# Another order of TensorE's work and other counts of zero matmuls in four stages of an eight-stage kernel

## The chip, the cores and the metric

The kernel runs on the 8 cores of one Trainium2 chip. Each core computes 2 of the 16 sequences of 256 tokens, by the same program, and the cores exchange nothing. The metric is the device time of a whole run in microseconds (us), which is that of the slowest core. Half of a core's tokens, one sequence, is called a half here; s = 0 and s = 1 name the two.

## The reference, cut to what matters

Four layers, each an attention and a feed-forward part, with a layer norm after each residual sum. The change touches the first attention, the second layer's attention, the last attention and the last feed-forward part.

```python
def _L0_attn_ref(x, Wq, bq, Wdown, bdown, Wup, bup, Wout, bout):
    q = x @ Wq + bq
    kv = (x @ Wdown + bdown) @ Wup + bup
    ...
    q, k = apply_rope(q), apply_rope(k)
    att = softmax(einsum('bthd,btgd->bthg', q, k) / sqrt(Dh))   # between the heads of one token
    out = einsum('bthg,btgd->bthd', att, v)
    return out.reshape(B, T, D) @ Wout + bout
...
def _L3_attn_ref(x, Wq, bq, Wk, bk, Wv, bv, Wo, bo):            # a window of 3 tokens
    ...
    return y @ Wo.T + bo
def _L3_ffn_ref(x, w_gate, w_up, w_down):                        # fp4_linear rounds both operands to 4 bits
    h = silu(fp4_linear(x, w_gate)) * fp4_linear(x, w_up)
    return fp4_linear(h, w_down)
x = layernorm(x + _L0_attn_ref(x, ...)); x = layernorm(x + _L0_ffn_ref(x, ...))
...                                                              # layers 1 and 2
x = layernorm(x + _L3_attn_ref(x, ...)); x = layernorm(x + _L3_ffn_ref(x, ...))
```

## The kernel before, in words

The program is eight blocks, the stages, one after the other; `Program.run` gives each engine its instruction list and ends the stage with a barrier of all engines. In the profile the stages begin, on its slowest core, near 0 (first attention, `head_attention`), 57 (its feed-forward part, `mixture`), 103 (second attention, `latent_attention`), 219, 298, 387, 469 (last attention, `window_attention`) and 494 us (last feed-forward part, `fp4_mlp`), and the last ends at 533.6. Each stage keeps X, the 512 tokens of the core, in SBUF, and ends with the class `Tail` for each half: the residual X is added into PSUM by a matmul with the identity (`pe_residual`, L86), statistics and norm follow on VectorE (L221 to L230, L96), with the reciprocal root on GpSimd (L107); where the next stage wants X transposed, TensorE turns it (L116), ScalarE takes its high part (L111) and VectorE its low part (L102).

The order of the work is written out by hand: every engine runs its list in order, and semaphores join the lists. A product in fp32 precision is three matmuls of rounded parts (`mm3`, L60 to L62). `keep_running(bank, n)` (L211) issues n matmuls of zeros whose results nobody reads.

First stage. TensorE projects latents (L425 to L431), then for each half queries, keys and, later, values (`raised`); VectorE multiplies by the rope tables (L540, L542), GpSimd adds (L370), TensorE turns queries and keys to token order (L451), ScalarE copies the keys (L394). There are four blocks of 128 tokens, two to a half. For each, VectorE multiplies queries by keys, 2048 wide (L552, L557; the fourth is GpSimd's, L374); for blocks 0, 1 and 3 TensorE sums the products with the identity (`sum_scores`, L471, 8 matmuls of 2 instructions each), for block 2 VectorE does. VectorE's `shift` takes the maximum off (L570, L571), ScalarE the exponential (L402), VectorE multiplies by the values (`pv_products`, L581, L585), TensorE sums for blocks 0 and 2 (`blend`, L478), VectorE normalises (L600). `project` turns the result (L485), adds residual (L86) and bias (L492) and multiplies by Wout (L495) after ScalarE's copy (L407). ScalarE waits in L386 for `tables_loaded`, which two DMAs (biases `vec` and tables `cs`) raise.

Second attention. VectorE norms X and hands `xn` (L1537) to TensorE, which meanwhile runs zeros and then turns it (L1361). Afterwards a pipeline of steps c follows, in which TensorE projects (L1381), VectorE multiplies by tables (L1560), GpSimd adds, ScalarE takes the high part, and TensorE forms scores for the maxima (`maximum`, L1408).

Last attention. Projections, products, sums over heads (L1973, L1975), 26 zeros, sums of exponentials turned (L1981), their inverses turned back (L1987), then residual (L86) and bias (L1993) of both halves, and last the product with Wo (L1997), which waits for `on` (L2036).

Last feed-forward part. X is coded to 4 bits (`code`, L2095 to L2117) half by half, turned (L2250), copied (L2219) and multiplied by gate and up weights (`gate_up`, L2256, two blocks of tokens t per half); ScalarE applies Silu (L2223), VectorE multiplies (h, L2310), and after all four products codes h half by half; ScalarE gives Abs and Sign for it (L2083, L2084). TensorE turns the coded h (L2276), adds the residual and multiplies by the down weights (L2282). Before it waits for the coded h of each half it runs 55 and 16 zeros.

## Time and profile before

| what | us |
|---|---|
| median of 3 runs | 537.15 (536.3 to 537.74) |
| the profiled execution | 535.38 |
| its span on the slowest core, core 6 | 533.57 |
| its spans over the 8 cores | 530.6 to 533.6 |
| TensorE / VectorE / ScalarE / GpSimd busy, of that span | 448.8 / 402.3 / 239.6 / 211.8 |

The busy times are means over stages with different limits, and so say little of any one of them. A stage is read in the timeline instead: which instruction started late, and after whom. In the rows further down a bracket [1.32 <-PE bank L495] says that the engine sat idle for 1.32 us and that TensorE's line 495 ended it. PEclk is TensorE's granted clock: 1.00 stands for 2.4 GHz, 0.50 for 1.2 GHz, and a value between is the mean of a stretch.

### The profile page before, as it was taken

How to read it: one execution, taken by the hardware profiler on the slowest of the kernel's cores; microseconds unless marked ns; L12 is line 12 of the kernel's file. 1: busy time of each engine (PE TensorE's matmuls, PEld its weight loads, DVE VectorE, ACT ScalarE, POOL GpSimd, SP SyncE). 2: the span in 40 equal slices, each digit the busy share in tenths (PEclk: the TensorE clock that was granted, in tenths of full speed). 3: DMA queues.
4: the chain of work that ended last, by engine and by line, in shares of the span. 5: the costliest groups of instructions: out<-in, count | busy, mean ns of one | idle time of the engine just before them, and what ended most of it. 6: DMA issues, size and time to landing. Idle time of an engine off the chain costs nothing. (4 is left out here: it accounts for less than half of the span.)

```text
span 533.6 us, 6884 instructions; the slowest of 8 cores (530.6 to 533.6 us)
## 1 busy us (share of the span) xinstructions
PE 448.8 (84%) x2310; PEld 325.7 (61%) x2310; DVE 402.3 (75%) x775; ACT 239.6 (45%) x418; POOL 211.8 (40%) x197
## 2 busy tenths in 40 slices
PE   8978889878999999799999647887788797976774
PEld 6756556667988998577777312222466574754463
DVE  4796488667777642597887759999689999875695
ACT  2440645035344425377774385555066653240430
POOL 2872114325444324134553236777213463231131
PEclk8788699999999999799999857999989998995598
DMA  6820200130000000233400500000032200000000
GB/s 152 220 94 2 79 1 1 37 88 0 1 1 1 2 1 21 80 92 105 131 0 1 140 0 0 1 0 1 0 124 79 94 11 0 1 1 1 0 2 20
DMA packets 10875, 21.14 MB, mean 40 GB/s; under 512 B 3060, under 2 KB 5720, under 8 KB 10776
## 3 DMA queue, kind: packets, MB, share of 16 engines
q1 hardware_dynamic: 10376, 18.72, 11.9%
q0 software_dynamic: 320, 1.84, 1.5%
q8 instruction: 18, 0.29, 0.3%
q10 hardware_dynamic: 144, 0.15, 0.1%
q14 instruction: 17, 0.14, 0.1%
HBM read 20.44 MB, written 0.26 MB: 39 GB/s over the span
## 5 line engine op out<-in xcount | busy, mean ns | idle before, releaser
L1101 DVE TENSOR_TENSOR f_hl<-bank,f_hh 128x512 fp32r<-128x512 f32 x92 | 63.0, 689 | 3.1 <-ACT f_hh L847 0.6
L792 POOL TENSOR_TENSOR f_w_l<-f_w_in,f_w_h 128x1024 fp32r<-128x1024 f32 (+1 forms) x19 | 41.6, 2188 | 47.1 <-ACT f_w_h L818 47.1
L805 POOL TENSOR_TENSOR f_acc<-f_acc,f_tmp 128x512 f32<-128x512 f32 x20 | 25.8, 1288 | 68.2 <-DVE f_tmp L1053 68.2
L1092 DVE CAST f_hh<-bank 128x512 fp32r<-128x512 f32 x69 | 47.4, 687 | 6.9 <-PE bank L62 4.6
L211 PE MATMUL bank<-still 128*128 128x256 bf16 x370 | 49.0, 290 | 3.2 <-PEq L205 2.1
L1696 POOL TENSOR_TENSOR m_hc<-m_h,m_cs 128x512 f32<-128x512 f32 x32 | 40.6, 1269 | 24.6 <-DVE m_h L1854 24.6
L60 PE MATMUL bank<-f_hh,f_w_h 128*128 128x512 f32 x92 | 41.4, 449 | 8.3 <-DVE f_hl L1101 8.3
L1778 PE MATMUL bank<-m_hc,idF 128*128 128x512 f32 x64 | 37.1, 669 | 10.1 <-POOL m_hc L1696 10.0
L211 PEld LDWEIGHTS bank<-still 128*128 128x128 bf16 x370 | 38.0, 104 | 11.0 <-issue 3.6
L838 ACT ACTIVATE bank<-bank 128x512 f32<-128x512 f32 x52 | 30.3, 584 | 31.0 <-PE bank L62 30.9
L1281 POOL TENSOR_TENSOR a_up_in<-a_up_in 128x256 f32<-128x256 f32 x32 | 23.0, 729 | 49.2 <-DVE a_up_in L1560 49.0
L1854 DVE TENSOR_TENSOR_SCAN m_h<-bank,m_dbu 128x512 f32<-128x512 f32 x32 | 38.9, 1218 | 0.0
L62 PE MATMUL bank<-f_hl,f_w_h 128*128 128x512 f32 x92 | 37.0, 403 | 0.0
L61 PE MATMUL bank<-f_hh,f_w_l 128*128 128x512 f32 x92 | 36.7, 399 | 0.0
L838 ACT ACTIVATE bank<-bank,f_b 128x512 f32<-128x512 f32 x40 | 26.4, 659 | 15.9 <-PE bank L62 14.8
L1734 ACT ACTIVATE bank<-m_delta,m_a 128x510 f32<-128x510 f32 x32 | 22.1, 690 | 23.5 <-DVE m_h L1854 23.2
L1449 PE MATMUL bank<-a_va,a_pt 128*128 128x65 f32 x256 | 30.9, 275 | 0.0
L1449 PEld LDWEIGHTS bank<-a_va,a_pt 128*128 128x128 f32 x256 | 29.8, 192 | 0.9
L1306 ACT ACTIVATE a_pt<-bank 128x512 f32<-128x512 f32 x32 | 18.7, 595 | 24.9 <-PE bank L1434 24.9
L60 PEld LDWEIGHTS bank<-f_hh,f_w_h 128*128 128x128 f32 x92 | 17.6, 191 | 19.5 <-DVE f_hl L1101 11.6
L1778 PEld LDWEIGHTS bank<-m_hc,idF 128*128 128x128 f32 x64 | 10.0, 195 | 30.6 <-POOL m_hc L1696 30.2
L1571 DVE TENSOR_REDUCE a_negm<-bank 128x2 f32<-128x512 f32 x32 | 22.1, 690 | 6.7 <-PE bank L1408 6.3
(382 smaller groups left out, 1161.1 us busy)
## 6 DMA issues: line engine op xcount, KB each, us to landing
f_w_in<-in_f_w SPq DMA_DIRECT2D x19, 512.0 KB, 4.0
a_up_in<-in_a_up SPq DMA_DIRECT2D x5, 512.0 KB, 10.4
f_w_in<-in_f_w SPq DMA_DIRECT2D x8, 256.0 KB, 5.0
m_sel<-in_m_sel POOLq DMA_DIRECT2D x1, 1024.0 KB, 8.7
f_sel<-in_f_sel POOLq DMA_DIRECT2D x3, 256.0 KB, 8.1
f_w_in<-in_f_w SPq DMA_DIRECT2D x1, 576.0 KB, 3.6
a_cs<-in_a_cs SPq DMA_DIRECT2D x2, 256.0 KB, 8.2
a_wout<-in_a_wout SPq DMA_DIRECT2D x1, 512.0 KB, 11.8
```

Of the source, the lines that this page charges most:

```text
L60: nc.tensor.matmul(out, wh, xh, start=start, stop=False)
L61: nc.tensor.matmul(out, wl, xh, start=False, stop=False)
L62: return nc.tensor.matmul(out, wh, xl, start=False, stop=stop)
L211: self.nc.tensor.matmul(bank[:, 0:T], self.still[:, 0:P], self.still[:], start=True, stop=True)
L792: pool.tensor_tensor(w_l[:, e % WR, :], w_in[:, e % RAW, :], w_h[:, e % WR, :].bitcast(F32), ALU.subtract).then_inc(w_low, 1)
L838: act.activation(hidden, hidden, act_fn, bias=b1[:, k:k + 1] if biases else 0.0).then_inc(h_act, 1)
L1092: v.tensor_copy(hh[:, k % HR, :], hidden).then_inc(h_high, 1)
L1101: v.tensor_tensor(hl[:, k % HR, :], hidden, hh[:, k % HR, :].bitcast(F32), ALU.subtract).then_inc(h_split, 1)
L1449: m = nc.tensor.matmul(out, pt[:, n % NP, k * T + t * P:k * T + (t + 1) * P], va[:, k, h, :], start=(k == 0), stop=(k == KC - 1))
L1696: pool.tensor_tensor(hc[:, q % RC, :], h[:, q % RH, :], cs[:, n % 2, :], ALU.mult).then_inc(hc_done, 1)
L1778: nc.tensor.matmul(ps[bY[k]][:], self.idF[:], hc[:, q % RC, :], start=(n == 0), stop=(n == NST - 1)).then_inc(sum_done, 1)
L1854: v.tensor_tensor_scan(h[:, q % RH, :], dA[q % RA], dbu[:, q % RD, :], 0.0, ALU.mult, ALU.add).then_inc(h_done, 1)
```

## The change

It moves work within TensorE's, VectorE's and ScalarE's lists and changes counts of zeros; what is computed stays the same. First stage: the queries of both halves come before the keys of either, the values before the turns; the 12 zeros before the sums go; the semaphore of the two tables is split in two; in `project` the residual comes first, as soon as one block of the half is normalised; `project(1)` comes before the turn of the first half's result; zeros 14, 16, 6 become 18, 20, 9; VectorE's `pv_products(3)` comes before the first half's statistics. Second attention: zeros 44 and 8 become 32 and 11, and 6 are added in steps 1 and 2. Last attention: residuals and biases move up behind the score sums, 26 zeros become 24, 30 are added at the end. Last part: 10 zeros ahead of the first turn; both gate and up products of a half together; Sign and Abs of the first half ahead of the second half's Silu; each half multiplied and coded before the next; the residual ahead of the zeros, 55 and 16 of which become 50 and 40.

```diff
@@ -284,18 +284,18 @@
         vec, cs = sb("vec", [P, 6]), sb("cs", [P, 2 * T])
-        w_loaded, up_loaded, tables_loaded, loaded = (sem("weights_loaded"), sem("raising_loaded"), sem("tables_loaded"),
-                                                      sem("constants_loaded"))
+        w_loaded, up_loaded, vec_loaded, cs_loaded, loaded = (sem("weights_loaded"), sem("raising_loaded"), sem("biases_loaded"),
+                                                              sem("tables_loaded"), sem("constants_loaded"))
         w_high, w_low, up_high, up_low = sem("weights_high"), sem("weights_low"), sem("raising_high"), sem("raising_low")
...
             sp.dma_start(up_in[:], I["a0_up"]).then_inc(up_loaded, 16)
-            for dst, src in ((vec, "a0_vec"), (cs, "a0_cs")):
-                sp.dma_start(dst[:], I[src]).then_inc(tables_loaded, 16)
+            sp.dma_start(vec[:], I["a0_vec"]).then_inc(vec_loaded, 16)
+            sp.dma_start(cs[:], I["a0_cs"]).then_inc(cs_loaded, 16)
             for dst, src in ((wout, "a0_wout"), (bout, "a0_bout"), (one_row, "one_row")):
...
-        TABLES, LOADED = 16 * 2, 16 * 3
+        LOADED = 16 * 3
@@ -381,7 +381,7 @@
                 load.scalar(act)
-                act.wait_ge(tables_loaded, TABLES)
+                act.wait_ge(vec_loaded, 16)
                 for s in range(S):
@@ -480,15 +480,16 @@
                 def project(s):
+                    if s == 0:
+                        pe.wait_ge(self.x_loaded, 32)
+                        pe.wait_ge(loaded, LOADED)
+                    pe.wait_ge(on_done[s], 1)
+                    tail[s].pe_residual()
                     pe.wait_ge(on_done[s], KC)
...
                     m.then_inc(ont_ps[s], 1)
-                    if s == 0:
-                        pe.wait_ge(self.x_loaded, 32)
-                        pe.wait_ge(loaded, LOADED)
-                    tail[s].pe_residual()
                     nc.tensor.matmul(bD[s][:, 0:T], one_row[:], bout[:], start=False, stop=False)
@@ -498,16 +499,15 @@
                 queries(0)
+                queries(1)
                 pe.wait_ge(up_low, 1)
                 keys(0)
-                queries(1)
                 keys(1)
+                for s in range(S):
+                    raised(s, 2, bB[s][:, T:2 * T]).then_inc(v_ps[s], 1)
                 pe.wait_ge(self.ident_loaded, 16)
...
                 turn_tokens(1)
-                for s in range(S):
-                    raised(s, 2, bB[s][:, T:2 * T]).then_inc(v_ps[s], 1)
-                self.keep_running(vtok_bank, 12)
                 sum_scores(0)
@@ -516,18 +516,18 @@
                 blend(2)
-                self.keep_running(bA[0], 14)
+                self.keep_running(bA[0], 18)
+                project(1)
                 tail[0].pe(pe)
-                project(1)
-                self.keep_running(bA[0], 16)
+                self.keep_running(bA[0], 20)
                 tail[1].pe(pe)
-                self.keep_running(bA[0], 6)
+                self.keep_running(bA[0], 9)
...
                 link = Chain(dve, dchain)
-                dve.wait_ge(tables_loaded, TABLES)
+                dve.wait_ge(vec_loaded, 16)
                 cos, sin = cs[:, 0:T], cs[:, T:2 * T]
@@ -600,6 +600,7 @@
+                dve.wait_ge(cs_loaded, 16)
                 rope(0, 0)
@@ -616,8 +617,8 @@
                 pv_products(2)
+                pv_products(3)
                 tail[0].dve_stats(dve, link)
-                pv_products(3)
                 normalise(3)
@@ -1355,12 +1356,12 @@
                 issued = {"values": 0, "turns": 0}
-                self.keep_running(ps[bMISC], 44)
+                self.keep_running(ps[bMISC], 32)
                 pe.wait_ge(xn_done, 1)
...
                 m.then_inc(xnt_ps, 1)
-                self.keep_running(ps[bMISC], 8)
+                self.keep_running(ps[bMISC], 11)
                 for i in range(S):
@@ -1490,6 +1491,8 @@
                             project(c, r)
+                    if c in (1, 2):
+                        self.keep_running(ps[bST[0]], 6)
                     if 0 <= x < NG:
@@ -1973,7 +1976,11 @@
                     nc.tensor.matmul(bA[s][:, 0:T], heads[:], prod[s][:, 2, :], start=True, stop=True).then_inc(s_ps[s], 1)
-                self.keep_running(bD[0], 26)
+                for s in range(S):
+                    pe.wait_ge(v_kept[s], 1)
+                    tail[s].pe_residual()
+                    nc.tensor.matmul(tail[s].out_ps, one_row[:], bo[:], start=False, stop=False)
+                self.keep_running(bD[0], 24)
                 for s in range(S):
@@ -1989,14 +1996,12 @@
                 for s in range(S):
-                    tail[s].pe_residual()
-                    nc.tensor.matmul(tail[s].out_ps, one_row[:], bo[:], start=False, stop=False)
-                for s in range(S):
                     pe.wait_ge(on_done[s], 1)
...
                     mm.then_inc(tail[s].y_ps, 1)
+                self.keep_running(bC[0], 30)
@@ -2223,15 +2228,19 @@
                 input_turned(0)
-                silu(0, 0)
+                for t in range(KC):
+                    silu(0, t)
                 input_turned(1)
-                silu(0, 1)
-                for t in range(KC):
-                    silu(1, t)
-                for s in range(S):
+
+                def h_sign(s):
                     act.wait_ge(ss_done[s], 1)
...
                     sign(act, s, h[s][:], NH, sign_done)
+
+                h_sign(0)
+                for t in range(KC):
+                    silu(1, t)
+                h_sign(1)
                 for s in range(S):
@@ -2258,24 +2267,25 @@
+                self.keep_running(bank[0][0], 10)
                 turn_input(0)
                 pe.wait_ge(w_kept, 1)
-                gate_up(0, 0)
+                for t in range(KC):
+                    gate_up(0, t)
                 turn_input(1)
-                gate_up(0, 1)
                 for t in range(KC):
...
                     pe.wait_ge(h_done[s], 1)
-                    self.keep_running(bank[s][3], (55, 16)[s])
+                    tail[s].pe_residual()
+                    self.keep_running(bank[s][3], (50, 40)[s])
                     pe.wait_ge(q_done[s], 2)
...
                     m.then_inc(hqt_ps[s], 1)
-                    tail[s].pe_residual()
                     pe.wait_ge(hqt_kept[s], 1)
@@ -2304,12 +2314,14 @@
                     rounded(s, xq[s][:].rearrange("p c d -> p (c d)"), NX).then_inc(q_done[s], 1)
-                for s in range(S):
+                def gated(s):
                     for t in range(KC):
...
                     m.then_inc(h_done[s], 1)
-                for s in range(S):
+
+                for s in range(S):
+                    gated(s)
                     dve.wait_ge(h_done[s], 1)
```

## Rows read from the trace of the kernel before

**Rows 1.** Spans of the cores: us from first to last instruction, mean granted TensorE clock

```profile
core 0: 530.9 us, clock 0.921
...
core 6: 533.6 us, clock 0.906
```

**Rows 2.** Windows of core 6: length, busy PE, PEld, DVE, ACT, POOL, PEclk, DMA, GB/s

```profile
9.50:19.80 10.30, 9.57 (x39) 7.42 (x40) 8.84 (x10) 4.75 (x12) 6.64 (x5) 0.50 0.73 170
118.80:122.20 3.40, 3.31 (x13) 2.59 (x11) 1.63 (x4) 1.30 (x3) 0.73 (x2) 0.50 0.00 0
480.60:493.80 13.20, 9.02 (x28) 6.01 (x27) 6.84 (x25) 0.00 (x0) 1.39 (x2) 0.50 0.00 1
493.80:504.50 10.70, 8.12 (x21) 5.08 (x22) 7.97 (x21) 5.11 (x11) 1.81 (x4) 0.50 0.00 0
```

**Rows 3.** Timeline of core 6, first stage up to the sums: start, busy, instruction

```profile
7.30 0.82 ACT L387 ACTIVATE a_lat_h<-bank,a_vec 32x256 fp32r<-32x256 f32 x2 [1.56 <-DMA a_cs<-in_a_cs]
...
13.58 4.49 DVE L552 TENSOR_TENSOR a_prod<-bank,a_ktok 128x2048 f32<-128x2048 f32 x2 [0.16 <-ACT a_ktok L394]
...
16.90 2.74 PE L211 MATMUL bank<-still 128*128 128x256 bf16 x12
...
19.44 3.79 PE L471 MATMUL bank<-a_prod,idF 128*128 128x256 f32 x16
...
27.16 0.42 DVE L570 TENSOR_REDUCE a_mx<-bank 128x16 f32<-128x256 f32 x1 [2.85 <-PE bank L471]
```

**Rows 4.** Timeline of core 1, the first products, at 2.4 GHz

```profile
11.86 2.29 DVE L552 TENSOR_TENSOR a_prod<-bank,a_ktok 128x2048 f32<-128x2048 f32 x1
```

**Rows 5.** Timeline of core 6, the end of the first stage

```profile
41.77 0.50 DVE L221 BATCH_NORM_STATS2 a_stats<-bank 128x6 f32<-128x128 f32 x2 [1.32 <-PE bank L495]
...
46.01 1.69 PE L211 MATMUL bank<-still 128*128 128x256 bf16 x14
...
49.57 0.44 PE L116 MATMUL bank<-idF,X 128*128 128x128 f32 x2 [1.87 <-DVE X L96]
...
51.97 0.49 DVE L221 BATCH_NORM_STATS2 a_stats<-bank 128x6 f32<-128x128 f32 x2 [2.45 <-PE bank L495]
```

**Rows 6.** Timeline of core 6, the second attention's start

```profile
103.44 4.96 PE L211 MATMUL bank<-still 128*128 128x256 bf16 x44 [2.07 <-PEq L205]
...
106.06 1.12 DVE L1537 TENSOR_SCALAR a_pt<-X,a_mv,a_rs 128x128 f32<-128x128 f32 x4 [1.12 <-POOL a_rs L1270]
...
108.24 0.60 PE L1361 MATMUL bank<-idF,a_pt 128*128 128x128 f32 x4
...
120.57 0.69 DVE L1560 TENSOR_TENSOR a_up_in<-bank,a_cs 128x512 f32<-128x512 f32 x1 [1.57 <-PE bank L1382]
```

**Rows 7.** Timeline of core 6, the end of the last attention

```profile
483.69 1.06 PE L86 MATMUL bank<-X,idF 128*128 128x256 f32 x2
483.77 0.74 DVE L2036 TENSOR_TENSOR a_on<-a_o,bank 128x256 f32<-128x256 f32 x2
...
488.13 2.08 PE L1997 MATMUL bank<-a_wo,a_on 128*128 128x128 f32 x8
489.39 0.50 DVE L221 BATCH_NORM_STATS2 a_stats<-bank 128x6 f32<-128x128 f32 x2 [4.89 <-PE bank L1997]
```

**Rows 8.** Waits of core 6 from 500 to 509 us: total, count, longest

```profile
DVE f_h L2310 <- ACT f_silu L2223: 4.2, 4, 2.4
```

**Rows 9.** Timeline of core 6, the last part

```profile
499.08 1.28 ACT L2223 ACT_TABLE_LOAD   x1
...
506.98 6.17 PE L211 MATMUL bank<-still 128*128 128x256 bf16 x55
...
507.54 0.78 ACT L2083 ACTIVATE f_abs<-f_h 128x704 f32<-128x704 f32 x1
...
508.11 0.88 DVE L2095 TENSOR_REDUCE f_absmax<-f_h 128x44 f32<-128x704 f32 x1
...
516.28 0.88 DVE L2095 TENSOR_REDUCE f_absmax<-f_h 128x44 f32<-128x704 f32 x1
```

## The prediction, made before the changed kernel ran

> **What bounds the kernel now.** I read the spans of the cores first: core 6 is the slowest at 533.57 us, core 0 the quickest at 530.9, with mean clocks of 0.906 and 0.921 [rows 1]. The profiled execution took 535.38 us, its span and 1.8 around it; the median shown is 1.77 above that. The sum is made on core 6 against 535.38, and 1.8 is added back at the end. Then I read windows, because a share of the whole span says nothing here. In four stretches that the change touches TensorE is busy most of the time (9.57 of 10.30 us in the first) and granted 0.50, the 1.2 GHz level [rows 2]. Then the timelines of those stretches, for which engine idles and who ends the wait: VectorE waits for TensorE's sums (2.85), for Wout (1.32 and 2.45), for a projection (1.57), for Wo (4.89), and through ScalarE's Silu for the gate and up products (4.2) [rows 3, 5 to 8]. So in these stretches VectorE carries the work and TensorE, often at half its speed, ends its waits. The change touches those waits; the other four stages keep their code, and I give them 0.
>
> **Part 1, first stage up to the sums.** Both queries now come before the keys, so VectorE's rope finds them ready, and the values come before the turns. On core 6 the products start at 13.58 [rows 3]; on core 1, at 2.4 GHz there, at 11.86 [rows 4]. I take about 11.9. Splitting the semaphore can take away part of ScalarE's 1.56 wait for the tables [rows 3]; that lies inside the same 1.7, since 11.86 is reached without it. VectorE waits for the tables one step later, with only the rope behind it. Two products take 4.49, so the first is there at 14.1. The 12 zeros, 2.74, stood right ahead of the sums at 16.90 and go. A sum of one block takes 3.79, 7.6 if all at 1.2 GHz; two sums and about 0.6 of turned values end at 22.3 or at 29.9, against 27.16 now [rows 3]. What VectorE has to do sets a floor: 27.16, less its wait of 2.85 and the 1.7, is 22.6. On core 6 the level was 0.50 until 19.80 [rows 2], through the 12 zeros; without them I put about half of the two sums, 1.9, at the lower level: 24.2. **-3.0** (ends -4.5 and +2.7).
>
> **Part 2, the end of the first stage.** Moving the fourth block's products ahead of the statistics fills the 1.32 wait [rows 5] with work that VectorE has to do anyway: -1.3. Queued behind it are the statistics, GpSimd's root and the first half's norm, which is not what ends this stage. `project(1)` stood behind the turn of the first half, which waited 1.87 for VectorE's norm at 49.57; VectorE then waited 2.45 until 51.97 for the second half's Wout [rows 5]. Ahead of that turn, and with its residual done while the second block is being normalised, it can be over by about 50.5: -1.3 more. The residual takes its waits for X and constants with it, one normalisation earlier; in none of my rows is either waited for, so 0 (up to 0.3). The zeros become 18, 20 and 9. At 14 in 1.69, 0.12 each [rows 5], four more are 0.5, which the old slack covers only if the turn still has it: I count +0.4. The 20 lie beside the second half's statistics and norm (at twice the price 2 us come out); the last 9 end about 0.1 behind VectorE's last norm. -1.3 -1.3 +0.4: **-2.2**, behind part 1's -3.0, which VectorE carries through. Ends: -2.7 (1.45 for the second term and the zeros hidden), and 0 (zeros at 0.24 eat 2 of it).
>
> **Part 3, second attention.** 44 zeros took 4.96, from 103.44 to past 108; VectorE's norm, four pieces in 1.12 from 106.06, was ready at 107.2, and the turn started at 108.24 [rows 6]. 32 zeros take 3.6 and end at 107.0: -1.0. 11 in place of 8 run while TensorE waits for the high and low parts, 0 (+0.3 if not). Six zeros (0.7) in step 1 stand where VectorE then waits: at 118.80 TensorE is at 0.50 for 3.4 us [rows 2], and VectorE waits 1.57 for a projection at 120.57 [rows 6]. If the zeros keep 2.4 GHz, 3.31 us of matmuls become 1.65, of which VectorE can gain its wait: -1.3; in step 2 the six have nothing to hide behind: +0.3. **-2.0** (ends -2.7 and +0.2).
>
> **Part 4, last attention.** Residual and bias, two matmuls of 0.5 each half plus bias, ran from 483.69, behind the inverses; `on` was ready near 484.5, and Wo came at 488.13, at 1.2 GHz; VectorE's statistics waited 4.89, until 489.39 [rows 7]. With those behind the score sums, beside GpSimd's and ScalarE's work on the exponentials, Wo starts at 484.6 and the statistics at 485.4: 4 us earlier for VectorE, whose work ends the stage. Residual now waits for the values' copy, with 24 zeros and the turn of the sums behind it; 24 zeros (2.7) still end before the sums are there by my count. But 30 zeros now stand behind Wo and the barrier waits for them: 3.3 us at 2.4 GHz, 6.7 at 1.2. TensorE would be done at 488.6 or 492.6, where VectorE ended at 492.8. I take the middle, 490.6: **-2.2** (ends -4.1 and -0.2). The other cores, whose clock was higher here, gain less.
>
> **Part 5, last part.** Both products of the first half come together, so VectorE's first h no longer waits: its four waits are 4.2 [rows 8]. The stage opens at 0.50 [rows 2], with 10 zeros, 1.1, hidden behind the first coding. At 2.4 GHz coding of the first half's h starts at 502.9 instead of 508.11 [rows 9], of which 1.06 comes back as the second half's h: -4.2. At 1.2 GHz `gate_up(0,1)` ends near 504.6, 2.7 behind the first, and of the gain -1.5 is left. 50 zeros at 6.17/55 = 0.112 are 5.6; they start behind the second half's products and the residual, near 506, and so end at 511.6, where the coding, 8.2 from 508.11 to 516.28 [rows 9], would now end at 511.1. The 40 zeros, 4.5, end 0.3 behind the second coding. So +0.5: **-3.7** (ends -4.2 and -1.5).
> Sign and Abs now stand between the Silus. One table load stands at 499.08 (1.28), and Abs follows the last Silu at 507.54 without another [rows 9], so I count 0; at most two loads, 2.6, part of it in ScalarE's waits. The Trainium skill, "ScalarE: Activation LUTs", section "Table sets: the hidden batching unit", says to do all calls of one table set before those of another; by it, if Sign were of another set than Silu, there would be two more loads. The trace speaks against it: Abs and Sign ran behind the last Silu without a load.
>
> **Sum.** -3.0 -2.2 -2.0 -2.2 -3.7 = -13.1 on core 6. Core 0 starts 2.7 lower [rows 1] and gains less in part 4, so it ends about level; the slowest of eight decides, and I keep back 1.6, part of today's 2.7 between them, for a core on which one stretch stays at the lower level: **-11.5**. 535.38 - 11.5 = 523.9, and 1.8 on top is 525.7: 526.0.
>
> **The rivals.**
> *Half of it.* The clock stays at 1.2 GHz in two or three of the five parts: part 1 at 0, part 2 at -1.0, part 4 at -0.2, part 5 at -1.5, part 3 at -2: -4.7 to -6, about 531.5. For it: all four windows stand at 0.50 though TensorE works in them. Against: core 1 ran the same code at 2.4 GHz.
> *It moves nothing.* The lower level holds in all moved stretches: +2.7, 0, -1.0, -0.2, -1.5, sum 0: 537.
> *Slower.* In the last part the zeros hold TensorE past the data. Fifty at 0.224 are 11.2, forty 9.0; the coding covers 8.2 of each, so it decides once a zero costs over 8.2/50 = 0.164. Then the second turn comes near 531 in place of 524.6: +6 instead of -3.7, and as the low level would then hold ahead of it too (+1.5), 543 to 544. Against: the 55 zeros of today ran at 0.112 [rows 9].
> *It holds everywhere.* Good ends of all but part 1: -16 to -18, about 520.
> *Table loads.* Two loads of 1.28 [rows 9] between the Silus, on the path once: +1.3, 527.3; the rule named above is its reason.
>
> **How the numbers follow.** The forecast 0.60, half 0.20, everywhere 0.08, nothing 0.06, slower 0.04, loads 0.02. A measurement of this kernel can tell about 0.3%, 1.6 us, from no change. Faster: 0.90; within: 0.06; slower: 0.04. The range reaches from 521.0 (part 1 and part 4 better by 1.5 and 1.9, the rest near the sum) to 532.5 (the half case and 1 for its spread); it leaves out some 0.15.
>
> **What would show it.** Right: products near 11.9 and the first maxima near 24 in the first stage; no wait over 0.5 of VectorE for Wout; the second attention's turn near 107.2 less what came before, and 1.00 in its steps 1 and 2; statistics of the last attention less than 1 us behind `on`; no wait over 0.6 for Silu, and no second table load. Wrong: windows at 0.50 over the sums or the 30 zeros, the barrier waiting for TensorE after the last attention, or VectorE's coded h waiting for the zeros; a gain in the stages that keep their code.

## The result, and the profile after

The changed kernel took 529.29 us (median of 4 runs, 528.44 to 530.56), the kernel before in the same rounds 536.72; the ratio is 0.9873, with a 95% interval of 0.9826 to 0.9921. Forecast were 526.0, in a range of 521.0 to 532.5, and faster. So the sign and the range held, and the size did not: 7.4 us came where 11.15 were forecast, and 529.3 lies nearer to the 531.5 of the half case than to 526.0. In some executions, whatever the kernel, the cores of one die run at a lower clock throughout and the time is some per cent longer (553.05 us in a run below whose others took 527.0 to 528.9); every figure here is from the others.

The spans of the cores come first again (us, mean granted clock of TensorE):

```profile
core 2: 528.8 us, clock 0.921
...
core 6: 522.3 us, clock 0.933
```

Core 6, on which the sum was made, went from 533.6 [rows 1] to 522.3: 11.3 less, against 13.1 forecast. But the slowest core is now core 2, which stood at 530.6 and gained only 1.8. The mean of the eight spans went from 532.3 to 525.4. Which core is slowest changes from execution to execution: in the four of the changed kernel it was core 2, 0, 5 and 0, and core 6 took 526.3, 524.8 and 526.3 in the other three. A figure of one core therefore belongs to the profiled execution.

The stages, each from its first TensorE instruction to that of the next, as means of the eight cores in the profiled executions (worked out from the timelines), show where it came from:

| stage | before | after | difference | difference on core 6 | forecast, core 6 |
|---|---|---|---|---|---|
| first attention | 56.5 | 52.75 | -3.8 | -6.1 | -5.2 |
| its feed-forward part | 45.5 | 46.2 | +0.7 | 0.0 | 0 |
| second attention | 116.9 | 116.1 | -0.7 | -0.15 | -2.0 |
| three unchanged stages | 249.7 | 249.9 | +0.2 | -1.0 | 0 |
| last attention | 24.0 | 23.2 | -0.8 | -1.5 | -2.2 |
| last feed-forward part | 39.7 | 37.2 | -2.5 | -2.5 | -3.7 |

On the mean every stage that was changed gained, and each less than was forecast for core 6. On core 6 itself the first attention gained more than forecast and the second next to nothing, and 1.0 came from stages that no edit touches. The timelines say why. First stage, core 6 (start, busy, instruction, idle before it and who ended it):

```profile
6.08 0.82 ACT L387 ACTIVATE a_lat_h<-bank,a_vec 32x256 fp32r<-32x256 f32 x2 [1.01 <-PE bank L431]
...
11.16 4.49 DVE L552 TENSOR_TENSOR a_prod<-bank,a_ktok 128x2048 f32<-128x2048 f32 x2 [0.25 <-ACT a_ktok L394]
...
13.51 6.08 PE L471 MATMUL bank<-a_prod,idF 128*128 128x256 f32 x16 [0.61 <-DVE a_prod L552]
...
23.52 0.43 DVE L570 TENSOR_REDUCE a_mx<-bank 128x16 f32<-128x256 f32 x1 [1.64 <-PE bank L471]
```

ScalarE no longer waits for the tables but for TensorE's latents, and the products start at 11.16 instead of 13.58 [rows 3]. Of that 0.65 is luck: ScalarE's first work on X starts at 4.04 instead of 4.69, when X has landed. On the mean of the cores the products start at 11.72 instead of 12.36, since before only cores 6 and 7 started later than 12.3. The first sum, though, takes 6.08 where it took 3.79 [rows 3]. The window over it (columns as in [rows 2]) names the clock:

```profile
13.50:19.60 6.10, 6.09 (x18) 4.90 (x19) 6.07 (x3) 2.81 (x7) 6.01 (x4) 0.60 0.75 258
```

At the end of that stage VectorE's wait of 1.32 ahead of the first statistics [rows 5] is gone, and that of 2.45 ahead of the second has become 1.10 on core 6:

```profile
42.12 0.50 DVE L221 BATCH_NORM_STATS2 a_stats<-bank 128x6 f32<-128x128 f32 x2
...
45.76 0.49 DVE L221 BATCH_NORM_STATS2 a_stats<-bank 128x6 f32<-128x128 f32 x2 [1.10 <-PE bank L496]
```

On the other seven cores it is 2.00 to 2.49 still. On core 0 the second half's sums (L478) ahead of it take 6.61 at a mean clock of 0.55, where they take 4.74 at 0.78 on core 6. In the second attention core 6 starts its turn as forecast, the zeros being 3.65 long; on core 2 the same 32 zeros run at 1.2 GHz for most of their time, take 5.32 and hold the turn 1.4 longer after the norm than on core 6. Five cores open like core 6 and three like core 2; before, the 44 zeros took 4.96 on four cores and 6.63 on the other four:

```profile
97.30 3.65 PE L211 MATMUL bank<-still 128*128 128x256 bf16 x32 [2.07 <-PEq L205]
...
101.08 0.66 PE L1362 MATMUL bank<-idF,a_pt 128*128 128x128 f32 x4
```

```profile
98.64 5.32 PE L211 MATMUL bank<-still 128*128 128x256 bf16 x32 [2.07 <-PEq L205]
...
103.80 0.60 PE L1362 MATMUL bank<-idF,a_pt 128*128 128x128 f32 x4
```

And the low stretch in its first steps did not go. It stands in step 3 on all eight cores, where VectorE waits 2.6 to 3.2 for a projection. Before, it stood there already on seven of the eight, with a wait of 2.97 to 3.34, and of 0.83 to 0.86 in step 2. The 1.57 in step 2 [rows 6] was core 6's alone; its wait in step 3 was 1.94 and is 2.73 now. Core 0 after, with a window, and core 0 before:

```profile
121.32 1.42 DVE L1563 TENSOR_TENSOR a_up_in<-bank,a_cs 128x512 f32<-128x512 f32 x2 [3.23 <-PE bank L1383]
```

```profile
118.10:121.50 3.40, 3.36 (x12) 2.98 (x13) 0.18 (x1) 2.01 (x4) 0.00 (x0) 0.53 0.00 0
```

```profile
125.14 0.69 DVE L1560 TENSOR_TENSOR a_up_in<-bank,a_cs 128x512 f32<-128x512 f32 x1 [2.97 <-PE bank L1382]
```

In the last attention (core 0) statistics follow `on` as forecast, with a wait of 0.83 instead of 4.89 [rows 7]. VectorE's last norm starts at 483.71 and is over at 484.44. The 30 zeros run from 481.63 to 486.00, and the next stage opens at 487.03:

```profile
481.02 0.49 DVE L221 BATCH_NORM_STATS2 a_stats<-bank 128x6 f32<-128x128 f32 x2 [0.83 <-PE bank L2001]
...
481.63 4.37 PE L211 MATMUL bank<-still 128*128 128x256 bf16 x30
...
483.71 0.73 DVE L96 TENSOR_SCALAR X<-bank,a_meanvar,a_rstd 128x128 f32<-128x128 f32 x2 [0.16 <-POOL a_rstd L107]
...
487.03 0.42 DVE L2100 TENSOR_REDUCE f_absmax<-X 128x16 f32<-128x256 f32 x1 [2.59 <-PEq L205]
```

The barrier waits for the zeros, 1.6 us past VectorE's work here and 2.5 on core 3. In the last part (core 0) the 4.2 of waits for Silu [rows 8] are gone. Silu follows Sign without another table load, and the coding of the first half's h starts 8.9 behind the stage's opening, where it started 14.3 behind it on core 6 before (508.11 [rows 9], the stage at 493.85):

```profile
495.93 0.89 DVE L2100 TENSOR_REDUCE f_absmax<-f_h 128x44 f32<-128x704 f32 x1
...
496.69 0.78 ACT L2089 ACTIVATE f_sign<-f_h 128x704 f32<-128x704 f32 x1
...
497.48 0.46 ACT L2228 ACTIVATE f_silu<-bank 128x352 f32<-128x352 f32 x1
...
505.16 0.79 ACT L2088 ACTIVATE f_abs<-f_h 128x704 f32<-128x704 f32 x1 [6.03 <-DVE f_h L2320]
...
506.53 0.58 ACT L2246 ACTIVATE f_hqt<-bank 128x512 f32<-128x512 f32 x1
...
507.44 2.93 PE L2292 MATMUL bank<-f_wd,f_hqt 128*128 128x128 f32 x12 [2.26 <-ACT f_hqt L2247]
...
510.93 4.53 PE L211 MATMUL bank<-still 128*128 128x256 bf16 x40
...
512.46 0.89 DVE L2122 SCALAR_TENSOR_TENSOR f_hq<-f_code,f_signscale 128x704 f32<-128x704 f32 x1
...
515.30 0.82 PE L2287 MATMUL bank<-idF,f_hq 128*128 128x128 f32 x6
```

Read the last three: the coded second half is ready at 513.35, and TensorE turns it at 515.30, because the 40 zeros last until 515.3. They began late, and two things stand ahead of them. The first half was turned by 505.2, but ScalarE, whose list goes in order, first gave Abs and Sign of the second half (505.16 to 506.5) and only then the copy that the down product waits for. And that product took 2.93, at a granted clock of 0.50; the second half's took 1.60 at 1.00. Runs below tell which of the two costs the time.

### The profile page after: what moved, and what is told of

It reads as the page before. It is cut to its first block and busy times, and to the rows that moved or that the text cites. A ratio compares the mean times of both kernels' runs of the same rounds, so it can differ in the third digit from the quotient of the medians.

```text
span 528.8 us, 7004 instructions; the slowest of 8 cores (522.3 to 528.8 us)
## 1 busy us (share of the span) xinstructions
PE 448.7 (85%) x2369; PEld 327.8 (62%) x2369; DVE 404.1 (76%) x775; ACT 239.1 (45%) x418; POOL 211.0 (40%) x197
## 5 line engine op out<-in xcount | busy, mean ns | idle before, releaser
L211 PE MATMUL bank<-still 128*128 128x256 bf16 x429 | 56.8, 291 | 3.2 <-PEq L205 2.1
L211 PEld LDWEIGHTS bank<-still 128*128 128x128 bf16 x429 | 44.4, 105 | 12.1 <-issue 3.5
L1781 PE MATMUL bank<-m_hc,idF 128*128 128x512 f32 x64 | 38.5, 698 | 8.6 <-POOL m_hc L1699 8.5
L1857 DVE TENSOR_TENSOR_SCAN m_h<-bank,m_dbu 128x512 f32<-128x512 f32 x32 | 38.8, 1216 | 0.0
L61 PE MATMUL bank<-f_hh,f_w_l 128*128 128x512 f32 x92 | 37.2, 404 | 0.0
L1737 ACT ACTIVATE bank<-m_delta,m_a 128x510 f32<-128x510 f32 x32 | 22.1, 690 | 24.0 <-DVE m_h L1857 23.7
L60 PEld LDWEIGHTS bank<-f_hh,f_w_h 128*128 128x128 f32 x92 | 18.0, 195 | 19.7 <-DVE f_hl L1102 12.3
L1574 DVE TENSOR_REDUCE a_negm<-bank 128x2 f32<-128x512 f32 x32 | 22.1, 690 | 6.7 <-PE bank L1409 6.2
```

The costliest lines, as they stand in the source:

```text
L60: nc.tensor.matmul(out, wh, xh, start=start, stop=False)
L61: nc.tensor.matmul(out, wl, xh, start=False, stop=False)
L211: self.nc.tensor.matmul(bank[:, 0:T], self.still[:, 0:P], self.still[:], start=True, stop=True)
L1781: nc.tensor.matmul(ps[bY[k]][:], self.idF[:], hc[:, q % RC, :], start=(n == 0), stop=(n == NST - 1)).then_inc(sum_done, 1)
L1857: v.tensor_tensor_scan(h[:, q % RH, :], dA[q % RA], dbu[:, q % RD, :], 0.0, ALU.mult, ALU.add).then_inc(h_done, 1)
```

## The experiments

My theory behind these rows: the new order pays what was forecast wherever the clock holds, and three counts of zeros take part of it back: none ahead of the sums, 30 behind Wo, 40 ahead of the last turn. The rival: those counts buy a clock that the stages behind them need, and what is missing is lost in another way, by the order itself or by waits that moved. Each run below starts from the changed kernel. "Stage" is again the mean of the eight cores in the profiled execution, "mean span" that of the eight spans over a run's executions (two to six; 525.5 for the changed kernel, with a standard error of 0.2). Totals that differ by under 1 us are not told apart here: the level in the stages that no edit touches differs from run to run by as much. Two stages are told apart well: in the runs that leave it alone, and the 12 zeros out, the first attention takes 52.4 to 52.75 and the second 116.0 to 116.3. The last attention takes 21.2 to 23.2 and the last part 36.6 to 37.9 in runs that do not touch them, so there the mean span or the single cores have to bear a difference out.

**The three counts.** Without the 30 zeros:

```diff
-                self.keep_running(bC[0], 30)
```

> The changed kernel without the 30 zeros at the end of the last attention. Theory A: they hold the barrier, since VectorE's last norm ends 1.6 us (core 0) to 2.5 us (core 3) before they do; without them the last attention takes about 21.2 us on every core instead of 22.6 to 23.8, the last part stays at 37.2 because its own 10 zeros keep the clock: the whole 1.5 to 2.5 us shorter than the changed kernel, about 527.3. Rival B: the zeros carry the clock into the last part; without them its opening falls to 1.2 GHz, it goes back to 38.5 to 39.6, and the whole is unchanged or up to 1 us longer, 529 to 530.

Ratio to the kernel before 0.9815 (0.9783 to 0.9847). The last attention takes 21.1, 2.1 less, the last part 37.3, as before; mean span 523.4. On core 1 the last norm starts at 485.74 and the last part opens at 487.52:

```profile
485.74 0.73 DVE L96 TENSOR_SCALAR X<-bank,a_meanvar,a_rstd 128x128 f32<-128x128 f32 x2 [0.15 <-POOL a_rstd L107]
...
487.52 2.15 PE L2252 MATMUL bank<-idF,f_wq 128*128 128x128 f32 x9 [3.64 <-PEq L205]
...
489.46 2.34 PE L211 MATMUL bank<-still 128*128 128x256 bf16 x10
...
491.62 0.69 PE L2258 MATMUL bank<-idF,f_xq 128*128 128x128 f32 x2
```

The rival is right that the opening falls: its turns take 2.15 instead of 1.17, its 10 zeros 2.34 instead of 1.25. But that lies beside the first coding. On seven of the eight cores the stage stays at 37.4 or less; core 0, where gate and up products were still at 1.2 GHz, took 39.2. Theory A.

What the zeros cost goes by the level on which they start. In the changed kernel Wo takes 1.55 to 2.08 on the eight cores, the zeros 4.4 to 5.3, and they end 1.6 to 2.5 past the norm. In a run further down that changes the first stage alone (both edits of its end undone), with the same 30 zeros, Wo took 1.16 and the zeros 3.44 on six cores. There they end 0.3 past the norm, and the last attention takes 20.8:

```profile
480.84 1.16 PE L2000 MATMUL bank<-a_wo,a_on 128*128 128x128 f32 x8 [1.25 <-DVE a_on L2040]
...
481.84 3.44 PE L211 MATMUL bank<-still 128*128 128x256 bf16 x30
...
484.27 0.73 DVE L96 TENSOR_SCALAR X<-bank,a_meanvar,a_rstd 128x128 f32<-128x128 f32 x2 [0.15 <-POOL a_rstd L107]
```

What the level gave there it took behind: on these six cores the gate and up products ran low, and the last part took 38.8 on four of them and 36.8 on two.

```diff
-                    self.keep_running(bank[s][3], (50, 40)[s])
+                    self.keep_running(bank[s][3], (50, 20)[s])
```

> The changed kernel with 20 instead of 40 zeros ahead of the second turn of the coded h in the last part. Theory A: the 40 hold TensorE past its data: the coded half is ready at 513.3 on core 0 and turned at 515.3, so 20 fewer (2.3 us) give back 1.9 us on every core, the last part 35.3 instead of 37.2, the whole about 527.4. Rival B: with fewer zeros the clock falls before the last down products, and these take up to 1.5 us longer, so that 0 to 0.5 is left.

Ratio 0.9834 (0.9803 to 0.9864), last part 35.6, 1.6 less; mean span 523.8. The turn now follows the data (core 0):

```profile
511.09 3.10 PE L211 MATMUL bank<-still 128*128 128x256 bf16 x20
...
513.34 0.89 DVE L2122 SCALAR_TENSOR_TENSOR f_hq<-f_code,f_signscale 128x704 f32<-128x704 f32 x1
...
514.29 0.88 PE L2287 MATMUL bank<-idF,f_hq 128*128 128x128 f32 x6
```

Seven cores take 35.4 or 35.5, 4.3 less than the mean before, which is the good end of part 5. One core stayed at 36.7.

But 40 zeros do not always cost this, and the queue on ScalarE alone does not make them. In the run without the second attention's zeros (below), whose last part is that of the changed kernel, three cores took 35.6 with all 40. There the copy stands behind Abs and Sign as well, but the down product takes 1.60, and the turn comes 0.3 after the data (core 1):

```profile
509.35 1.60 PE L2290 MATMUL bank<-f_wd,f_hqt 128*128 128x128 f32 x12 [2.26 <-ACT f_hqt L2245]
...
511.23 4.53 PE L211 MATMUL bank<-still 128*128 128x256 bf16 x40
...
514.38 0.89 DVE L2120 SCALAR_TENSOR_TENSOR f_hq<-f_code,f_signscale 128x704 f32<-128x704 f32 x1
...
515.60 0.82 PE L2285 MATMUL bank<-idF,f_hq 128*128 128x128 f32 x6
```

On all eight cores of the changed kernel that product takes 2.0 to 2.9 and the turn comes 1.9 or 2.0 after the data. So it is the low level in the first half's down product and behind it that makes 40 too many.

```diff
                 turn_tokens(1)
+                self.keep_running(vtok_bank, 12)
                 sum_scores(0)
```

> The changed kernel with the 12 zeros put back ahead of the sums of the first stage. The first sum takes 6.1 to 6.7 us now, at 1.2 GHz for the most part, behind gaps of 0.45, 0.86 and 1.0 in TensorE's work. Theory A: the zeros fill the last gap, the level is kept more often, and the first stage is 0 to 1.5 us shorter. Rival B, the prediction's: they run at the low level themselves and stand ahead of the sums, so that the third maximum comes 1 to 1.7 us later and the first stage is as much longer.

Ratio 0.9806 (0.9774 to 0.9839), first stage 51.0, 1.7 less; mean span 521.9. This is against the prediction, which counted the 12 zeros as 2.74 to be saved. Core 5, and then core 0:

```profile
12.89 1.47 PE L211 MATMUL bank<-still 128*128 128x256 bf16 x12
14.20 3.65 PE L471 MATMUL bank<-a_prod,idF 128*128 128x256 f32 x16
```

```profile
12.51 2.71 PE L211 MATMUL bank<-still 128*128 128x256 bf16 x12
...
15.06 3.62 PE L471 MATMUL bank<-a_prod,idF 128*128 128x256 f32 x16
```

On core 5 the zeros run at 2.4 GHz; on core 0 and five others at 1.2 for most of their time, and there they delay the sum by 1.3 to 1.7 us. Either way the sum behind them takes 3.6 to 4.0 instead of 5.3 to 6.7. Another 1.8 of the 3.6 came in the two stages behind, which no edit touched: 45.6 instead of 46.2, and 115.0 instead of 116.1. It is not one run's luck alone: the two other runs below that add just these zeros to an unchanged second attention took 115.0 and 115.3 there. In this run VectorE's wait in step 3 is 1.96 on six cores.

**What the order is worth.** The old order at the head of the first stage, with the 12 zeros (the semaphore stays split):

```diff
                 queries(0)
-                queries(1)
                 pe.wait_ge(up_low, 1)
                 keys(0)
+                queries(1)
                 keys(1)
-                for s in range(S):
-                    raised(s, 2, bB[s][:, T:2 * T]).then_inc(v_ps[s], 1)
                 pe.wait_ge(self.ident_loaded, 16)
                 turn_tokens(0)
                 turn_tokens(1)
+                for s in range(S):
+                    raised(s, 2, bB[s][:, T:2 * T]).then_inc(v_ps[s], 1)
+                self.keep_running(vtok_bank, 12)
```

> The changed kernel with the order of the kernel before at the head of the first stage (keys of the first half ahead of the second queries, values behind the turns) and its 12 zeros; the semaphore stays split. Beside the run with the new order and 12 zeros (first product with the values at 24.16 on the mean, stage 51.0) it tells what the new order is worth. Theory A: the order brings the products 0.65 forward, no more; 24.8 to 25.2, stage 51.7 to 52. Rival B: the values behind the turns run at 1.2 GHz ahead of the sums as in the kernel before, 26.5 to 27, stage 53.4 or more.

Ratio 0.9879 (0.9854 to 0.9905). The first product with the values starts at 26.16 on the mean (23.1 to 27.4 over the cores), the stage takes 53.1: beside the run with the new order and the 12 zeros, 2.0 and 2.1 more. Nearer to B than to A. The products start no later (11.57 and 11.72 on the mean), so it is not the queries: on core 0 values and zeros stand between the turns and the sums at 1.2 GHz, and the sums start at 17.65 instead of 15.06:

```profile
13.54 0.58 PE L60 MATMUL bank<-a_lat_h,a_uh 32*128 32x256 f32 x1
...
15.11 2.74 PE L211 MATMUL bank<-still 128*128 128x256 bf16 x12
17.65 4.30 PE L471 MATMUL bank<-a_prod,idF 128*128 128x256 f32 x16
```

Beside the kernel before, whose first product with the values starts at 27.45, this run is 1.3 earlier with the old order and the old zeros. Of the edits that stand ahead of that product only the split semaphore is left in it; no run puts it back alone, so that it brought the 1.3 is not shown. And the mean span, 523.9, is 1.6 below that of the changed kernel: the old order with the zeros is no worse than the new one without them.

The end of the first stage, undone in three ways:

```diff
                 pv_products(2)
-                pv_products(3)
                 tail[0].dve_stats(dve, link)
+                pv_products(3)
```

> The changed kernel with the fourth block's products back behind the first half's statistics (VectorE's list alone). The prediction's part 2: VectorE waits again 1.0 to 1.3 for Wout ahead of the statistics, and the first stage is 1.0 to 1.3 longer, about 53.9 on the mean of the cores. Rival: the statistics are off the path that ends the stage and TensorE now has more to do; 0 to 0.4.

First stage 52.6, as changed (52.75): the rival. Wout comes in time, and VectorE's wait is 0.26 on core 1 and under 0.05 on the others, where it was 0.96 to 1.32 before on all cores but core 1 (1.32 on core 6 [rows 5]):

```profile
37.07 0.50 DVE L221 BATCH_NORM_STATS2 a_stats<-bank 128x6 f32<-128x128 f32 x2 [0.26 <-PE bank L496]
```

```diff
-                    pe.wait_ge(on_done[s], 1)
-                    tail[s].pe_residual()
                     pe.wait_ge(on_done[s], KC)
...
                     m.then_inc(ont_ps[s], 1)
+                    tail[s].pe_residual()
...
-                project(1)
                 tail[0].pe(pe)
+                project(1)
```

> The changed kernel with the second half's projection back behind the turn of the first half's result, and the residual back behind the turn inside it; zeros as changed. The prediction's part 2: VectorE's wait ahead of the second statistics goes from 1.1 to 2.0 back to about 2.5 or more, and the first stage is 1.3 longer, plus up to 0.7 because the 18 zeros now run ahead of a turn with less slack: 54 to 54.7 on the mean. Rival: VectorE's wait in the changed kernel (1.1 to 2.0) shows that Wout ends it in either order; under 0.5.

First stage 53.0: 0.3 more, where 1.3 were forecast. The wait ahead of the second statistics is back at 2.45 on core 1, from 2.01. Both edits undone together (first stage 53.3):

> The changed kernel with both edits of the first stage's end undone (the fourth block's products back behind the statistics, the second half's projection back behind the turn and the residual back inside it), zeros as changed. Undone alone, the one cost 0.1 and the other 0.25 us between the first product with the values and the stage's end (27.59 and 27.75 instead of 27.50; 29.07 before). Theory: each does the other's work, one late Wout ahead of the first statistics; undone together they cost what the kernel before had, 1.2 to 1.6, so 28.7 to 29.1. Rival: they are worth 0.1 and 0.25 in any company, and the 1.57 came from the other counts of zeros: 27.9.

From the first product with the values to the stage's end 27.92, against 27.50 changed and 29.10 before. Undone alone they cost 0.1 and 0.26 of this, together 0.42: they add, and are small in any company, the rival again. The other 1.2 came without them. Before, cores 1, 3 and 5 took 29.4 to 30.8 for this and the others 28.5 to 28.8; on core 1 the 16 zeros took 3.62 there, at the lower level. Other counts and an earlier start came together, and no run separates them. In the whole time the two edits do not show as a gain at all: with the one, the other and both undone the mean span is 524.6, 524.8 and 524.2, 0.7 to 1.3 below the changed kernel's, as the last attention, which these runs do not touch, took 22.1, 22.5 and 21.2 instead of 23.2.

Residuals and biases of the last attention back behind the inverses, on top of the run without the 30 zeros:

```diff
-                for s in range(S):
-                    pe.wait_ge(v_kept[s], 1)
-                    tail[s].pe_residual()
-                    nc.tensor.matmul(tail[s].out_ps, one_row[:], bo[:], start=False, stop=False)
                 self.keep_running(bD[0], 24)
...
+                for s in range(S):
+                    tail[s].pe_residual()
+                    nc.tensor.matmul(tail[s].out_ps, one_row[:], bo[:], start=False, stop=False)
                 for s in range(S):
                     pe.wait_ge(on_done[s], 1)
```

> The changed kernel without the 30 zeros at the end of the last attention, and with residuals and biases back behind the inverses. Beside the run without the 30 zeros (last attention 21.1 on the mean) this tells what moving the residuals is worth. The prediction's part 4: VectorE's wait for Wo goes back from 0.5 to 1.0 up to 4.9, last attention 23 to 25.3 as in the kernel before: 2 to 4 us. Rival: the move is worth no more than the four matmul pairs at 2.4 GHz, about 2, and the rest of 25.3 was the clock.

The last attention takes 24.15 instead of 21.1: 3.0 us, 22.9 or 23.0 on four cores, 25.4 on the four at 1.2 GHz. The mean span is 525.9, 2.5 more than without the 30 zeros alone. So the move is worth 1.8 where the clock held anyway and 4.3 where it did not. On core 3 the wait is back:

```profile
484.80 0.50 DVE L221 BATCH_NORM_STATS2 a_stats<-bank 128x6 f32<-128x128 f32 x2 [4.67 <-PE bank L2000]
```

Those four cores also pay in the last part, 39.4 instead of 37.1 or 37.2 on the others.

**The second attention.** Without the zeros in its steps 1 and 2:

```diff
-                    if c in (1, 2):
-                        self.keep_running(ps[bST[0]], 6)
```

> The changed kernel without the 6 and 6 zeros in steps 1 and 2 of the second attention. Theory A: they only moved the low clock from step 2 to step 3, where VectorE now waits 2.9 to 3.2 us for a projection; without them the second attention takes as long or up to 0.7 us less (each six cost 0.83 on TensorE ahead of the maxima), 115.0 to 117.0. Rival B, the prediction's: they save 1.3 less 0.3, so that without them the second attention is 1.0 us longer on the mean of the cores.

Neither as it was argued. The stage takes 115.0 on three cores, 117.9 on one and 119.6 or 119.7 on four: 117.7 on the mean, 1.6 more. The mean span, 525.2 (of two executions), hardly differs; the later stages were shorter in that run. The three cores at 115.0 are those whose 32 zeros ran at 2.4 GHz; the other five opened low, where only three did in the changed kernel, so part of the 1.6 is chance. On a 119.6 core (core 1) the low level comes twice, in step 2 and in step 3, and VectorE waits in both:

```profile
116.88 0.69 DVE L1561 TENSOR_TENSOR a_up_in<-bank,a_cs 128x512 f32<-128x512 f32 x1 [2.16 <-PE bank L1383]
...
124.07 0.69 DVE L1561 TENSOR_TENSOR a_up_in<-bank,a_cs 128x512 f32<-128x512 f32 x1 [3.34 <-PE bank L1383]
```

Beside cores of the changed kernel that open alike (115.6 or 115.7, and 116.9), the twelve zeros cost 0.7 on the ones and save 1.0 to 2.8 on the others.

```diff
-                self.keep_running(ps[bMISC], 32)
+                self.keep_running(ps[bMISC], 44)
...
-                self.keep_running(ps[bMISC], 11)
+                self.keep_running(ps[bMISC], 8)
```

> The changed kernel with 44 and 8 zeros at the start of the second attention as before, in place of 32 and 11. The prediction's part 3: 12 zeros end 1.0 us later than the norm needs, so the second attention is 1.0 longer on every core, 117.1 on the mean. Rival: at 32 the clock falls or rises otherwise in the steps behind, so that the mean moves by less than 0.5 or the other way, as single cores stand at 115.6 or 117.0 by that already.

116.3 on the mean, 0.15 more: the rival. The 1.0 of part 3 is there at the turn: it starts 4.80 behind the stage's opening instead of 3.78 where the zeros keep 2.4 GHz, and 6.47 instead of 5.16 where they do not. Step 3 gives it back. On seven cores VectorE waits 1.95 or 1.96 there, as on core 2, where the changed kernel waits 2.6 to 3.2:

```profile
122.04 1.29 DVE L1563 TENSOR_TENSOR a_up_in<-bank,a_cs 128x512 f32<-128x512 f32 x2 [1.95 <-PE bank L1383]
```

So the stage takes 115.3 on the three cores with both, 116.7 on the core that waits 3.34 in step 3, and 116.9 or 117.0 on the four that open low. The mean span, 524.5, is 1.0 below the changed kernel's.

**The combined kernels.** The three counts together:

> The changed kernel with the three edits of the runs before together: 12 zeros back ahead of the first stage's sums, none at the end of the last attention, 20 instead of 40 in the last part. If each acts in its own stage, their gains on the mean of the cores add: 3.6 + 2.1 + 1.6 = 7.3 below the changed kernel's 525.5, 518.2, and about 521 on the slowest core. If part of the 3.6 was luck of the later stages (the second attention was 1.1 shorter there), 519.5 to 521 on the mean.

Ratio 0.9761 (0.9692 to 0.9829), mean span 518.2 (of two executions), as added up. The first stage takes 51.1, the last attention 21.0, the last part 35.9: each edit acts in its own stage. And with the second attention's zeros moved into TensorE's waits for the maxima:

```diff
-                    if c in (1, 2):
-                        self.keep_running(ps[bST[0]], 6)
                     if 0 <= x < NG:
                         maximum(x, 0)
+                    if c in (1, 2):
+                        self.keep_running(ps[bST[0]], 5)
...
                         maximum(x, 1)
+                    if c == 2:
+                        self.keep_running(ps[bST[0]], 7)
```

> The combined kernel (12 zeros ahead of the sums, none at the end of the last attention, 20 in the last part) with the 6 and 6 zeros of the second attention's steps 1 and 2 moved into TensorE's own waits for VectorE's maxima: 5 behind each step's first maximum's scores, 7 behind the second of step 2. There TensorE waits 0.8 and 1.0 us, so they should cost nothing, and the level should hold into step 3, where VectorE waits 2.0 at 2.4 GHz and 2.8 to 3.2 at 1.2 GHz. Theory: second attention 113.5 to 114.3 on all cores (115.0 on the mean without), 517 on the mean. Rival: the level falls elsewhere for it; 115 or more.

522.07 us, ratio 0.9735 (0.9712 to 0.9758). The second attention takes 114.4, 113.7 or 113.8 on four cores and 115.0 or 115.1 on the others; VectorE's wait in step 3 is 1.95 or 1.96 on all eight (core 2 below, of the slower four), so the level held there, and what is left between the groups lies at the stage's start, where the turn came 1.4 later:

```profile
103.94 1.00 DVE L1548 TENSOR_SCALAR a_pt<-bank,a_ln 128x256 f32<-128x256 f32 x2 [2.07 <-PE bank L1363]
...
120.05 1.29 DVE L1566 TENSOR_TENSOR a_up_in<-bank,a_cs 128x512 f32<-128x512 f32 x2 [1.95 <-PE bank L1384]
```

The mean span, 518.0, is that of the kernel without this last edit, so on the whole it showed nothing that can be told. The whole gain on the kernel before is 14 us, about twice that of the change as it was made.

## Why the prediction was right, and what was mis-sized

The mechanism held in the main: VectorE carries the work in the four stretches, and its waits for TensorE were what the change took. Three of them went: for the first Wout, for Wo (4.89 to under 1) and for Silu. The wait for the sums shrank, the one for the second Wout stayed at 2.0 to 2.5 on seven cores, and the one for the projection stayed in step 3. The likeliest case had the right sign, and the size was off in every part. On the mean of the cores each part fell short; on core 6, for which the sum was made, parts 1 and 2 gave more than forecast (3.6 and 2.5) and parts 3 to 5 less. Three of the signs that the prediction gave for being wrong came out: the low level over the first sum (0.60) and at the start of the 30 zeros, the barrier waiting for TensorE after the last attention, and the coded h waiting for the zeros.

- **Part 1** (-3.0 on core 6). On the mean the first product with the values came 2.2 earlier (27.45 to 25.24), on core 6 3.6, of which 0.65 is the earlier X. The term for the zeros was wrong in sign. The text said "The 12 zeros, 2.74, stood right ahead of the sums at 16.90 and go", and kept only 1.9 for the lower level. On core 6 their going cost 2.3 on the first sum (3.79 to 6.08), and putting them back gained 1.7 in the stage. The new order paid 2.0. The split semaphore, which the prediction counted inside another term, may have brought 1.3; no run shows it.
- **Part 2** (-2.2). Measured 1.6 on the mean, but not by the terms given. The two edits, counted as two times 1.3, are worth 0.1 and 0.26, and 0.42 together. The first wait went, but the products moved ahead of it only changed places with the statistics, and VectorE still waits for the second Wout. What brought the other 1.2, the counts of zeros (counted as a cost of 0.4) or something else, stays open.
- **Part 3** (-2.0). Measured 0.7. The -1.3 for a low stretch in steps 1 and 2 was read from core 6, the one core that waited 1.57 there; the other seven waited in step 3, and after the change all eight do. The -1.0 for fewer zeros came at the turn and was given back in step 3, where VectorE waits 0.7 to 1.2 longer than with the old counts.
- **Part 4** (-2.2). Measured 0.8 on the mean, 1.5 on core 6. The move is worth 3.0 on the mean and the 30 zeros cost 2.1. The prediction named both and took the middle; TensorE ended past it, since the zeros began at 1.2 GHz (4.37 on core 0, 5.29 on core 3, against 3.3). Where Wo kept 2.4 GHz in another run they cost 0.3.
- **Part 5** (-3.7). Measured 2.5. With 20 zeros seven cores reach the whole -4.2. That it is the order's is read from the timeline, as the waits for Silu are gone and the coding starts 5.4 earlier; no run puts the old order back. The 40 zeros, counted as 0.3 past the coding, cost 1.6 on the mean. They do end 0.3 past it where the first half's down product keeps 2.4 GHz. On all eight cores of the changed kernel it did not: the product took 2.0 to 2.9 instead of 1.60, and the zeros began late or ran low themselves. The copy that waits behind Abs and Sign delays the product by 1.4 on every core and was not in the sum either; alone it cost nothing that shows. So the rival "slower" came in small, at a price of 0.11 to 0.13 for a zero and not 0.164. The table loads of the other rival did not come.
- **The slowest core.** 1.6 was kept back for a core on which a stretch stays low. In the profiled execution core 2 lost more: 1.9 in the feed-forward part behind the first attention, and 1.8, 0.6 and 1.0 in the three stages that no edit touches, all of which I gave 0. On core 6 alone the sum was off by 1.8, and that with 1.0 of luck from these three stages.

That the time came out inside the range is the mechanism's doing. That it lies between the likeliest case and the half case is a mixture: each core has its own level in each part, in each execution anew, and the slowest tells the time.

## What to carry to other kernels

Zeros that keep the clock are priced by what stands behind them and by the level on which they start: 12 in front of a sum of 3.6 that would else take 5.3 to 6.7 paid for themselves even when they ran at 1.2 GHz, while 30 in front of a barrier and 20 more in front of a waiting turn cost about 2 us each where the level had fallen ahead of them, and 0.3 where it had not. Read a wait on all cores before it enters a sum: 1.57 in step 2 stood on one core of eight. A wait that goes is worth nothing if the engine waits as long for the next thing. And where each of eight cores has its own level, make the sum on the mean of the cores stage by stage, and the forecast for the slowest of them.

## What the runs showed of the hardware that I had not expected

The same code takes one of a few lengths, by the level of the clock in one stretch: the second attention without its zeros 115.0, 117.9 or 119.6 us within one execution, the last attention with late residuals 22.9 or 25.4. And an edit in one stage shifts which of them comes in stages that it does not touch: with 12 zeros in the first attention the second took 114.3 on six of eight cores, and with 0 on none. A level that is kept in one stage can be lost in the next: six cores that kept 2.4 GHz to the end of the last attention took 20.8 there, and 36.8 or 38.8 in the last part, where the others took 22.5 and 37.2.
